# Splitting h into two fp16 halves in token layout, turning them by DMA, and a new order around the convolution

**Trace summary.** The page is one execution under the profiler, slowest core; times in us unless marked ns, Lnnn a source line. Parts: engine busy times, 40 slices in busy tenths (PEclk is TensorE's granted clock), DMA queues, the critical chain, the costliest instruction groups (busy, mean ns, idle before and its releaser), DMA issues.

```text
span 235.0 us, 3867 instructions
## 1 busy us (share of the span) xinstructions
PE 200.7 (85%) x1326; PEld 135.0 (57%) x1326; DVE 176.4 (75%) x349; ACT 108.7 (46%) x210; POOL 102.6 (44%) x174
## 2 busy tenths in 40 slices
PE   7648988999997979789999799668875599999974
PEld 2235636586764747458778588532533366756652
DVE  1847884888879577567999999976763599975690
ACT  2255647675755724340792001231140957657633
POOL 3440533234273130658999889700216043133420
PEclk9976999999999999999999999965999599999999
DMA  6898000000000000002323133100000001000001
GB/s 223 292 416 263 4 0 0 4 0 3 1 3 0 0 4 0 3 0 72 108 71 110 45 89 93 43 4 0 0 0 0 3 0 45 3 22 22 22 3 67
DMA packets 9810, 11.98 MB, mean 51 GB/s; under 512 B 832, under 2 KB 8640, under 8 KB 9792
## 3 DMA queue, kind: packets, MB, share of 16 engines
q1 hardware_dynamic: 9648, 11.21, 14.3%
q10 hardware_dynamic: 144, 0.53, 0.6%
HBM read 10.69 MB, written 1.05 MB: 50 GB/s over the span
## 4 chain that ended last, share of the span: by engine, by line
DVE 33%; PE 28%; issue 19%; POOL 14%; ACT 3%; DMA 1%; POOLq 0%; DVEq 0%; ACTq 0%
PE ring L513 9%; DVE oT L927 8%; DVE z L925 7%; DVE nmax L868 3%; POOL rot_b L1168 3%; DVE kv L1078 3%; POOL kv L1199 2%; PE pq L290 2%; DVE ham L1039 2%; PE pacc L555 2%; POOL rot_a L1162 2%; POOL hv L1272 2%; PE pacc L548 1%; DMA xs<-x 1%; POOL skc L1177 1%
## 5 line engine op out<-in xcount | busy, mean ns | idle before, releaser
L1272 POOL TENSOR_TENSOR hv<-pT,hrc 128x1024 f32<-128x1024 f32 x7 | 13.3, 1902 | 50.0 <-DVE htop L1059 50.0
L1199 POOL TENSOR_TENSOR kv<-vT,cT 128x512 f32<-128x512 f32 x32 | 34.0, 1066 | 2.2 <-PE ring L395 2.2
L1052 DVE SCALAR_TENSOR_TENSOR pT<-ring,sw,pT 128x1024 f32<-128x1024 f32 x8 | 10.3, 1282 | 17.6 <-PE ring L513 10.4
L925 DVE TENSOR_TENSOR z<-ring,cT 128x512 f32<-128x512 f32 x32 | 21.8, 680 | 1.6 <-PE ring L395 1.6
L927 DVE TENSOR_REDUCE oT<-z 128x64 f32<-128x512 f32 x32 | 22.0, 686 | 1.1
L653 ACT ACTIVATE pT<-ring 128x1024 f32<-128x1024 f32 x16 | 16.4, 1025 | 13.3 <-PE ring L336 13.3
L868 DVE TENSOR_REDUCE nmax<-ring 128x8 f32<-128x1024 f32 x16 | 19.0, 1219 | 3.5 <-PE ring L314 3.5
L1162 POOL TENSOR_TENSOR rot_a<-raw,tab 128x320 f32<-128x320 f32 x7 | 6.7, 961 | 33.7 <-ACT raw L602 33.7
L393 PE MATMUL ring<-kv,toep 128*128 128x256 f32 x64 | 20.1, 397 | 0.7 <-POOL kv L1199 0.5
L395 PE MATMUL ring<-kv,toep 128*128 128x256 f32 x64 | 19.5, 387 | 0.0
L394 PE MATMUL ring<-kv,toep 128*128 128x256 f32 x64 | 19.5, 387 | 0.0
(11 more groups left out here) (178 smaller groups left out, 522.6 us busy)
## 6 DMA issues: line engine op xcount, KB each, us to landing
toep<-filt SPq DMA_DIRECT2D x32, 128.0 KB, 2.0
cT<-ctx_t SPq DMA_DIRECT2D x2, 512.0 KB, 8.9
w1f<-w1t SPq DMA_DIRECT2D x1, 1024.0 KB, 11.2
w2f<-w2t SPq DMA_DIRECT2D x1, 1024.0 KB, 12.8
w3f<-w3t SPq DMA_DIRECT2D x1, 1024.0 KB, 14.9
out<-res SPq DMA_DIRECT2D x8, 128.0 KB, 1.7
xs<-x SPq DMA_DIRECT2D x1, 768.0 KB, 6.8
tab<-table ACTq DMA_DIRECT2D x1, 516.0 KB, 3.8
```

Source lines behind the costliest of these rows:

```text
L925: tt(zt, y, ci, ALU.mult).then_inc(sem("z_ready"), 1)
L1199: Q.tensor_tensor(kv[:, t % NSLOT, :, :, :], vi, cj, ALU.mult).then_inc(sem("kv_ready"), 1)
L1272: Q.tensor_tensor(split(hv[:, u, :], NF), split(hid[:, u, :], NF), over(hrc[:, u, :], QG), ALU.mult)\
```

**Starting point.**

| | before |
|---|---|
| median of 3 runs | 236.08 us |
| profiled execution: time, span | 237.1 us, 235.0 us |
| busy share: TensorE, VectorE, ScalarE, GpSimd | 85%, 75%, 46%, 44% |
| granted TensorE clock, 150 to 158 and 158 to 166 us | 0.77, 0.59 of full |
| granted TensorE clock, 183 to 191 us | 0.66 of full |
| TensorE busy, 175 to 183 us | 3.84 of 8 us |
| last dequantisation of h (L1078), end | 228.3 us |

**Task.**

```python
x = x + attn(layernorm(x), Wq, Wk, Wv, Wo)
x = x + conv_gate(layernorm(x), k, fside, ctx, ctx, 8)   # causal convolution, products with ctx before and after, a sum
def quant_act(x):          # groups of 64
    s = clip(max(abs(xg)), 1e-5)
    return round(clip(xg * (127 / s), -127, 127)) * (s / 127)
def bitlinear(x, w):
    return quant_act(x) @ (sign(w) * mean(abs(w))).T
xn = layernorm(x)
h = silu(bitlinear(xn, w1)) * bitlinear(xn, w2)    # 1024 wide
x = x + bitlinear(h, w3)
```

**Modification.** For all sequences but the last, ScalarE copies hq to an fp16 high half in token layout (hhs) and GpSimd subtracts it from hq (hls); both lie in the space of qT, which attention has left. SyncE issues two transposing DMAs a sequence into hhi and hlo, and the stores of results are put between them. The last sequence keeps the old way, in ring banks 2 and 3. Down products come one step later. Gate products go to ring banks 2 and 3 (sequence 0: to the banks of pq and pproj, now one tensor), up products to ring banks 0 and 1. The first transposes of x and the norms of the second half have new places, and scaling of x comes in earlier rounds for the first pair and later for the second.

```diff
+        hs = qT[:, :, :, :].rearrange("p u h t -> p (u h t)")[:, 0:4 * FF].bitcast(F16)
+        hhs = hs[:, 0:2 * FF].rearrange("p (u c) -> p u c", u=2)
+        hls = hs[:, 2 * FF:4 * FF].rearrange("p (u c) -> p u c", u=2)
-        pq = stack.enter_context(nc.psum_tensor("pq", [P, 2 * 512], BF16))
+        duo = stack.enter_context(nc.psum_tensor("pq_pproj", [P, 2, 512], F32))
-        pproj = stack.enter_context(nc.psum_tensor("pproj", [P, 512], F32))
+        pq, pproj = duo[:, 0, :].bitcast(BF16), duo[:, 1, :]
+        def gate_banks(b):
+            return duo if b == 0 else ring[:, 2:4, :]
...
         # SyncE
+            def turn_h(b):
+                u = b % 2
+                if b >= 2:
+                    sp.wait_ge(sem("down_ps"), b - 1)
+                sp.wait_ge(sem("hhs_ready"), b + 1)
+                sp.dma_start(hhi[:, u, :, :], hhs[:, u, :], transpose=True).then_inc(sem(f"hhi_in{u}"), 16)
+                sp.wait_ge(sem("hls_ready"), b + 1)
+                sp.dma_start(hlo[:, u, :, :], hls[:, u, :], transpose=True).then_inc(sem(f"hlo_in{u}"), 16)
+            for b in range(B - 1):
+                at_step(store, b - 2)
+                turn_h(b)
+            for b in range(B - 3, B):
+                store(b)
...
         # TensorE, up(b, m)
                 if b == 0:
                     pe.wait_ge(sem("signs_ready"), 3)
+                    if m == 0:
+                        pe.wait_ge(sem("x3_ready"), 2)
+                    else:
+                        pe.wait_ge(sem("z_ready"), ROUNDS - 2)
+                elif b == 1 and m == 0:
                     pe.wait_ge(sem("z_ready"), ROUNDS)
...
             for t in range(6, ROUNDS):
                 conv(t)
-                if t == G + 4:
+                if t == G + 7:
                     scale_means()
-                if t in (G + 1, G + 2):
-                    t_o(2 * (t - G - 1))
-                    t_o(2 * (t - G - 1) + 1)
-                if t == ROUNDS - 2:
-                    t_xq(0)
-                    less_xhi(0)
+                if t in (G + 4, G + 5):
+                    t_o(2 * (t - G - 4))
+                    t_o(2 * (t - G - 4) + 1)
+            t_xq(0)
+            less_xhi(0)
             pe.wait_ge(sem("sw_ready"), 2)
-            for s in range(B + 2):
+            for s in range(B + 1):
                 at_step(up, s, 0)
-                at_step(t_h, s - 2)
                 at_step(up, s, 1)
                 if s == 0:
                     for b in range(HB, B):
                         t_o(b)
                 at_step(t_xq, s + 1)
-                at_step(less_hhi, s - 2)
-                at_step(down, s - 2)
+                at_step(down, s - 3)
                 at_step(less_xhi, s + 1)
-                at_step(down_low, s - 2)
+                at_step(down_low, s - 3)
+            t_h(B - 1)
+            down(B - 2)
+            less_hhi(B - 1)
+            down_low(B - 2)
+            down(B - 1)
+            down_low(B - 1)
...
         # ScalarE
+            def high_h(b):
+                u = b % 2
+                act.wait_ge(sem("hq_ready"), b + 1)
+                if b >= 2:
+                    act.wait_ge(sem(f"hhi_in{u}"), 16 * (b // 2))
+                    act.wait_ge(sem("hls_ready"), b - 1)
+                copy(hhs[:, u, :], hq[:, u, :]).then_inc(sem("hhs_ready"), 1)
...
-            for s in range(B + 2):
+            for s in range(B + 1):
+                if s >= 2:
+                    high_h(s - 2)
                 at_step(silu, s)
-                at_step(e_h, s - 2, 0)
-                at_step(e_h, s - 2, 1)
-                if s > 1 and s < B:
-                    at_step(round_h, s - 1)
+                if 1 <= s < B:
+                    round_h(s - 1)
                 at_step(e_xq, s + 1)
-                at_step(low_h, s - 2, 0)
-                at_step(low_h, s - 2, 1)
                 at_step(low_x, s + 1)
-                if s == 1:
-                    round_h(0)
-                if s in (1, 3):
-                    norm3(s + 3)
-                    norm3(s + 4)
+                if s in (2, 3):
+                    norm3(2 * s)
+                    norm3(2 * s + 1)
+            for stage in (e_h, low_h):
+                for j in range(2):
+                    stage(B - 1, j)
...
         # VectorE
-                if t == G + 11:
+                if t == G + 9:
                     scales_x(0)
-                if t == G + 12:
+                if t == G + 10:
                     dequant_x(0)
-            scales_x(1)
-            dequant_x(1)
-            for s in range(B + 3):
+            for s in range(B + 4):
                 if s != B:
-                    at_step(result, s - 3)
+                    at_step(result, s - 4)
...
                 at_step(scales_h, s)
                 if s == 0:
+                    scales_x(1)
+                    dequant_x(1)
                     residual3(2)
...
         # GpSimd
+            def low_part(b):
+                u = b % 2
+                gp.wait_ge(sem("hhs_ready"), b + 1)
+                if b >= 2:
+                    gp.wait_ge(sem(f"hlo_in{u}"), 16 * (b // 2))
+                Q.tensor_tensor(hls[:, u, :], hq[:, u, :], hhs[:, u, :], ALU.subtract).then_inc(sem("hls_ready"), 1)
+
             for s in range(B):
+                at_step(low_part, s - 1)
                 if s < B - 1:
                     at_step(scale_h, s)
                 at_step(relative_h, s)
```

More of the change, by code:

```diff
@@ L208, in pair_bank @@
         def pair_bank(pair):
-            return (pproj[:, :], pq[:, :].bitcast(F32))[pair % 2]
+            return (pproj[:, :], duo[:, 0, :])[pair % 2]
         def hidden_banks(b):
-            return (ring[:, 0, :], ring[:, 1, :]) if b == B - 1 else (pq[:, :].bitcast(F32), pproj[:, :])
+            return (ring[:, 2, :], ring[:, 3, :]) if b == B - 1 else (duo[:, 0, :], pproj[:, :])
+        def gate_banks(b):
+            return duo if b == 0 else ring[:, 2:4, :]
         def down_bank(b):
@@ L240, in _, with store @@
                 sp.dma_start(toep[:, t % U, :], filt[t % G, :, :]).then_inc(sem(f"toep_in{t % U}"), 16)
-            for b in range(B):
+            def store(b):
                 sp.wait_ge(sem("out_ready"), b + 1)
                 sp.dma_start(out[b, :, :], res[:, b % 2, :]).then_inc(sem(f"out_stored{b % 2}"), 16)
+            def turn_h(b):
[11 more added lines that the diff above has]
+                store(b)
             for u in range(2):
@@ L465, in t_o @@
                 else:
-                    pe.wait_ge(sem("x3_ready"), (b - HB) // 2 + 1)
+                    pe.wait_ge(sem("gate_ready"), 1)
                 rows = pair_bank(b // 2)[:, (b % 2) * C:(b % 2 + 1) * C]
@@ L512, in up @@
                         for k in range(CK):
-                            last = mm(ring[:, 2 * m + f, :], part[:, u, k, :], w[:, k, f * 512:(f + 1) * 512],
+                            last = mm((gate_banks(b), ring)[m][:, f, :], part[:, u, k, :], w[:, k, f * 512:(f + 1) * 512],
                                       start=(n == 0), stop=(n == 2 * CK - 1))
@@ L520, in t_h @@
                 pe.wait_ge(sem("hq_ready"), b + 1)
[L521 to L526, removed]
+                pe.wait_ge(sem("gate_ready"), B)
                 for k in range(FK):
@@ L536, in less_hhi @@
                 for j in range(2):
-                    pe.wait_ge(sem("hhi_ready"), 2 * b + j + 1)
+                    pe.wait_ge(sem("hhi_ready"), j + 1)
                     mm(hidden_banks(b)[j], neg_ident_bf[:, :], hhi[:, u, 4 * j:4 * j + 4, :].rearrange("p k t -> p (k t)"),
@@ L546, in down @@
                     pe.wait_ge(sem("out_ready"), min(b, B - 2))
+                if b < B - 1:
+                    pe.wait_ge(sem(f"hhi_in{u}"), 16 * (b // 2 + 1))
                 for k in range(FK):
@@ L551, in down_low @@
                 u = b % 2
+                if b < B - 1:
+                    pe.wait_ge(sem(f"hlo_in{u}"), 16 * (b // 2 + 1))
                 for k in range(FK):
-                    if k % 4 == 0:
-                        pe.wait_ge(sem("hlo_ready"), 2 * b + k // 4 + 1)
+                    if b == B - 1 and k % 4 == 0:
+                        pe.wait_ge(sem("hlo_ready"), k // 4 + 1)
                     last = mm(down_bank(b)[:, 0:C], hlo[:, u, k, :], w3s[:, k, :], start=False, stop=(k == FK - 1))
@@ L733, in silu @@
                     act.wait_ge(sem("hid_ready"), b - 1)
-                nc.scalar.activation(gate[:, u, :], ring[:, 0:2, :].rearrange("p g t -> p (g t)"), ACT.Silu,
+                nc.scalar.activation(gate[:, u, :], gate_banks(b)[:, 0:2, :].rearrange("p g t -> p (g t)"), ACT.Silu,
                                      scale=sw[:, 0:1]).then_inc(sem("gate_ready"), 1)
@@ L745, in e_h @@
                 u = b % 2
-                act.wait_ge(sem("hT_ps"), 2 * b + j + 1)
+                act.wait_ge(sem("hT_ps"), j + 1)
                 if b >= 2:
@@ L758, in low_h @@
                 u = b % 2
```

(22 more changed lines are left out.)

**Forecast.** A new loop through ScalarE, GpSimd and dequantisation sets the end: h from 167.5, seventh at 212.5, last at 217, then 6.7 us, span 223.7, time near 225; plus 1 us for GpSimd beside VectorE, 226 us, range 219 to 237.

**Outcome.** The edit cost 3.5% of the run time.

The changed kernel takes 244.29 us (median of 4 runs, 243.0 to 244.62) against 236.01 us for the kernel before beside it: ratio 1.035, interval 1.028 to 1.042. It is slower. The profiled execution took 244.31 us, span 242.3 us. From the page after: busy time, share of the span and instructions of each engine.

A forecast was written before the change was run, and what follows sets the result against it.

The forecast's parts named there:

- The start of the gate products: Sequence 0's gate products on TensorE no longer wait for the last z and start near 157 us, 2.5 us earlier.
- the full clock: Without the idle stretch that halved TensorE's clock, the first gate and up products save another 2.5 us.
- moving the norms behind the silu: ScalarE's normalisations of sequences 4 to 7 no longer hold the pipeline, which stood behind them up to 182.58 us.
- First h: The first dequantised h of the pipeline was expected near 167.5 us.
- The loop: ScalarE copy 1.06, GpSimd subtraction 1.9, scaling 1.90, rounding 1.06, dequantisation 1.22, handovers 0.35: 7.5 us a sequence.
- The last scaling step: From the seventh dequantised h at 212.5 us to the last, which VectorE scales, some 4.5 us, at 217.
- The end: The 6.7 us behind the last dequantised h stay, so the span ends near 223.7 us.
- The strongest way to the other side: Transposing DMAs in one queue cost 9 us, ending near 234; at 12 us a sequence, near 256 us; slower 0.13.

**Why the prediction was wrong.**

The forecast was 226 us, a gain of 10; the kernel takes 244.29 us, a loss of 8.3. Faster was named as the likely side with a chance of 0.82, and the time lies above the upper bound of 237. The forecast added up where the first dequantised h would be, six rounds of a loop, one last step and an unchanged end. All four terms were too small, by 5.9, 5.7, 2.1 and 4.9 us.

**Main cause: the low half of h on GpSimd.** Its fp16 subtraction takes 2.13 us a sequence, stands on GpSimd ahead of the next scaling, and holds up VectorE while it runs. With the new orders around the convolution, the new banks and the moved norms alone, and h split and turned on TensorE, the kernel took 228.43 us, so the new way with h (split before it is turned, turned by DMA, down products a step later) costs 15.9 us. With that way kept, DMAs and all, but no subtraction, it took 231.34 us: 13.0 us less. In the profiled spans the 15.9 us divide into 11.0 us by which the last dequantisation starts later (229.51 against 218.51 us; 215.25 without the subtraction) and 4.9 us more behind it (12.8 against 7.9). The 4.9 us are not the subtraction's: without it 13.8 us stand there.

**What held.** The start of the gate products was put near 157 us and came at 157.94; the full clock was forecast, it was granted (1.00 from 157 to 165 us, 0.59 from 158 to 166 before), and the first products took 3.63 us instead of 6.08; moving the norms behind the silu was to end a stall, and the second dequantisation came at 180.09 instead of 186.10 us. Alone, the new orders gain 7.6 us; they are 3.0 us ahead at the first dequantisation and 8.1 at the second (177.98 against 186.10). What each of them is worth was not tried.

**First h: mis-sized by 5.9 us.** The first dequantised h was put at 167.5 us and was there at 173.4; before the change, at 176.3. The forecast gave reasons for 5 us of that, 2.5 by the earlier start and 2.5 by the clock, which lead to 171.3; for the other 3.8 it gave none. Start and clock together did bring 4.1 us. But VectorE's own order was left out of the sum: the change puts the scaling of x for sequences 2 and 3 between the first group scales and that dequantisation, 3.5 us on the chain (164.83 to 168.32), ahead of the two residuals with their statistics and the next h that stood there before.

**The loop: seen, but not as a reason against the change.** The prediction named the loop through high half, subtraction, scaling, rounding and dequantisation and gave it 7.5 us. In its last rounds it takes 7.92: the loop was right, and its size nearly so. Over sequences 0 to 6 it takes 50.7 us and not 45.0, most of it in the two rounds in which VectorE also scales x, 9.9 and 9.2 us; without the subtraction these two take 7.7 each. Two terms were too small. The subtraction was sized as the scaling, 1.9 us, and is 2.13. And VectorE stands while GpSimd subtracts, for which the forecast added 1 us in all: the group scales on 128x16 elements took 2.15 us beside a subtraction and 0.17 alone, in five of the eight sequences, and in the two long rounds four small operations on the scales of x took 0.86 to 1.89 us, against 0.12 and 0.17 alone, beside the subtraction or the scaling. The trace of the kernel before had this to show, beside GpSimd's scaling:

```profile
160.79 0.17 DVE L1018 TENSOR_SCALAR xsc<-xam 128x8 f32<-128x8 f32 x1
...
189.03 1.90 POOL L1272 TENSOR_TENSOR hv<-pT,hrc 128x1024 f32<-128x1024 f32 x1 [6.99 <-DVE htop L1059]
...
189.78 1.18 DVE L1018 TENSOR_SCALAR xsc<-xam 128x8 f32<-128x8 f32 x1
```

The same operation took 0.17 us alone and 1.18 beside the scaling, to 30 ns behind the scaling's end. Since 7.5 was above TensorE's 6.83 us a sequence, and above the 7.27 us that the kernel before took on average from sequence 1 to 6, the prediction's own numbers made h's new way a loss on every sequence; the gain rested on the new orders, which need no split of h on GpSimd.

**Order or blocking.** Both, and taking one away leaves the other. In the changed kernel they hold the next scaling at the same time: GpSimd subtracts until 211.58 us, VectorE's group scales stand until 211.62, and the scaling starts at 211.99, behind their reciprocal. An estimate from these rows: had VectorE not stood, the scaling could have started 0.4 us sooner at most. With the scaling put ahead of the subtraction the late period fell only from 7.92 to 7.35 us, and the time to 242.53 us, because the subtraction then lay over the dequantisation: 2.64 us beside it, 1.22 without. With no subtraction the late period was about 6.0 us. So the new order won 0.57 of the 1.9 us, and the 1.4 that it left are VectorE's stand at the dequantisation. The Trainium skill, "SBUF — State Buffer", section "Who interferes with whom", says that a VectorE instruction with two SBUF inputs contends with a GpSimd instruction that reads SBUF, and that issue order decides which one blocks. The trace agrees: the dequantisation reads int8 values and scales from SBUF, started behind the subtraction and took 1.42 us longer, and h itself, which has one input in PSUM, took 1.25 us beside the scaling on GpSimd (177.41 us in the changed kernel), no longer than alone (1.28). The group scales have a single input, so this rule on two inputs does not cover them; that they stand is what the traces show.

**The last scaling step.** From the seventh h to the last 4.5 us were forecast and 6.6 came; the group scales of the last sequence stood through the seventh subtraction, that of sequence 6 (2.14 us instead of 0.17).

**The end: 11.6 us behind the last h, not 6.7.** The down products come a step later now, and those of sequence 5 wait for the result of sequence 4, which VectorE takes behind the last dequantisation. TensorE has nothing to do from 223 to 231 us, its granted clock falls to a mean of 0.59 there, and when it is released three sequences are still to be multiplied, where before it was the last alone; the first runs at half rate (3.6 us for 16 products, 1.76 later: an estimate from these rows is that 1.8 us of the end are clock). With that result taken earlier the kernel took 242.32 us, 2.0 us less: the products leave the end, but later ones run slow in their place. How much of the end is order and how much clock was not tried apart.

**The strongest way to the other side was the wrong one.** A slower kernel was thought to come from the transposing DMAs, priced at 8.9 to 12 us a sequence after a load of 512 KB that took 8.9 us. One transpose of 256 KB landed in 2.7 to 2.9 us, TensorE's long waits name VectorE's result and not a DMA, and without the subtraction the kernel with both DMAs is faster than before (231.34 against 236.05 us). What carried the time past the range was on GpSimd and VectorE, not in a queue.

The sum of the four terms closes: 5.9 (first h) + 5.7 (six rounds) + 2.1 (last step) + 4.9 (end) = 18.6 us, the difference of the forecast span 223.7 and the measured 242.3. From span to time the forecast took 1.3 us; the profiled executions have 2.1 before and 2.0 after.

**What to carry to other kernels.**

Taking work off the busiest engine helps only if what takes it over is not a longer loop: here TensorE gave up about 1.3 us a sequence and the chain scaling, rounding, dequantising got 2.1 us more on GpSimd. Before moving an elementwise operation to GpSimd, list what VectorE does in the same stretch, down to the smallest operations, and look in the trace at hand for those that take longer beside a GpSimd operation. Here tensor_scalar operations on 128x8 and 128x16 elements and the dequantisations stood until it was done; a reduction over 128x512 elements beside the scaling did not (0.68 us at 164.75 us in the changed kernel, as alone). And when a change bundles new orders with a new data path, price them apart: here one part was worth -7.6 us and the other +15.9.

**What the runs showed of the hardware.**

- A VectorE operation on 128x16 elements took 2.15 us instead of 0.17 beside a 2.12 us GpSimd subtraction, and ended 40 ns behind it; a 1.22 us dequantisation took 2.64. An operation on 128x8 elements took 1.18 us instead of 0.17 beside a GpSimd multiplication of 1.90 us (kernel before, 189.78 us); a reciprocal on 128x8 elements beside such a one took its 0.20 us (changed kernel, 185.70 us).
- A transposing DMA of 128x1024 fp16 from SBUF to SBUF landed in 2.7 to 2.9 us, and two in a row with some 1.3 us between their starts.
- An fp16 result of GpSimd from fp32 and fp16 inputs cost 2,126 ns for 128x1024 elements; the fp32 product of the same size 1,900.
- After some 9 us without work (222.4 to 231.2 us) TensorE's first 16 down products took 3.6 us against 1.76; its granted clock had a mean of 0.59 from 223 to 231 us. With products moved into the gap the time fell by 2.0 us, and later products ran slow (1.92 us for 8 where they took 1.04).
